# Gate statistics from TensorE's moments, and TensorE's experts 1 to 3 in a loop with register addresses

## The edit

The mean and variance of a row of gw = P P^T no longer come from gw. TensorE sums the moments of P over the tokens (a 49 x 49 matrix and a column of 49 sums), ScalarE scales and copies them, and TensorE multiplies each tile of P by them. VectorE forms mean and variance over all 1024 entries from that, without gw. Experts 1 to 3 of TensorE become a loop of three turns; W1 (the stationary operand) and W2 and the bias row (moving operands) are addressed by the loop's register. The order of the products is unchanged.

```diff
+            def up_product(k, c, done):
+                m = slice(512 * (k // HT % 2), 512 * (k // HT % 2) + 512)
+                split_product(PS[:, up_bank(k), :], (W1hi[:, c], W1lo[:, c], W1st[:, c]),
+                              tuple(X2[:, r, m] for r in range(4)), W1st[:, c]).then_inc(done, 1)
...
+            def up_steps_of(f, e, half):
+                for j in range(HT):
+                    k = 2 * HT + half * HT + j
+                    pe.wait_ge(s.h_act, STEPS * f + 2 * HT * e + half * HT + j - 3)
+                    up_product(k, bass.ds(e * HID + j * 128, 128), s.f1_done)
...
+                for n in range(TILES):
+                    mm(PS[0:64, 2, 0:GP], pg[:, n, 0:64], pg[:, n, 0:GP], start=n == 0, stop=n == TILES - 1)
+                for n in range(TILES):
+                    last = mm(PS[0:64, 2, GP:GP + 1], pg[:, n, 0:64], one_tile[:, 0:1], start=n == 0, stop=n == TILES - 1)
+                last.then_inc(s.moments_done, 1)
                 if f is not None:
                     for k in range(SOON, EARLY - len(AMID)):
                         up_step(f, k)
                 pe.wait_ge(s.pt_hi, 2 * (i + 1))
                 pe.wait_ge(s.pt_lo, 2 * (i + 1))
+                pe.wait_ge(s.moments_ready, i + 1)
+                for n in range(TILES):
+                    last = mm(PS[:, 6, n * 64:n * 64 + GP + 1], PT_B[0:64, n * 128:(n + 1) * 128], moments[:, :], start=True, stop=True)
+                last.then_inc(s.forms_done, 1)
...
+                def down_tiles(first_tile, slot, b2_at, w2_at):
+                    for k in range(4):
+                        if first_tile is not None:
+                            pe.wait_ge(s.y_acc, first_tile + k - 1)
+                        elif k >= 2:
+                            pe.wait_ge(s.y_acc, 4 * UNITS * f + k - 1)
+                        o = PS[:, 6 + k % 2, 0:CH]
+                        mm(o, ones16, b2_at, start=True, stop=False)
+                        for j in range(HT):
+                            tok = slice(k * 128, (k + 1) * 128)
+                            mm(o, h_hi[:, slot, j, tok], w2_at(j, 0), start=False, stop=False)
+                            mm(o, h_hi[:, slot, j, tok], w2_at(j, CH), start=False, stop=False)
+                            last = mm(o, h_lo[:, slot, j, tok], w2_at(j, 0), start=False, stop=j == HT - 1)
+                        last.then_inc(s.f2_done, 1)
+
+                def down_of(e, half):
+                    pe.wait_ge(s.h_lo_done, STEPS * f + 2 * HT * e + (half + 1) * HT)
+                    down_tiles(4 * UNITS * f + 8 * e + 4 * half, half, b2_rows[:, bass.ds(e * CH, CH)],
+                               lambda j, at: W2f[:, bass.ds(e * (HT * 2 * CH) + (j * 2 * CH + at), CH)])
...
                 down_proj(0)
-                for u in range(1, UNITS):
-                    if u + 1 < UNITS:
-                        for k in range((u + 1) * HT, (u + 2) * HT):
-                            up_step(f, k, free)
-                    if u == UNITS - 1 and before_last is not None:
-                        before_last()
-                    down_proj(u)
+                with pe.Fori(1, EXPERTS) as e:
+                    up_steps_of(f, e, 0)
+                    down_of(e - 1, 1)
+                    up_steps_of(f, e, 1)
+                    down_of(e, 0)
+                if before_last is not None:
+                    before_last()
+                down_proj(UNITS - 1)
...
# ScalarE
+                act.wait_ge(s.moments_done, i + 1)
+                nc.scalar.mul(moments[:, :], PS[0:64, 2, 0:GP + 1], S_P ** -2).then_inc(s.moments_ready, 1)
...
# VectorE
-                for n in range(TILES):
-                    dve.wait_ge(s.gw_ready, TILES * i + n + 1)
-                    last = v.bn_stats(gst[:, n, :], gw[:, n, 0:512])
-                settled(last)
-                for n in range(TILES):
-                    last = v.bn_aggr(gmv[:, n, :], gst[:, n, :])
+                dve.wait_ge(s.forms_done, i + 1)
+                forms = bank(6).rearrange("p (n c) -> p n c", n=TILES)
+                prod = scr[:, 0:TILES * GP].rearrange("p (n c) -> p n c", n=TILES)
+                settled(v.tensor_tensor(prod, forms[:, :, 0:GP], pg[:, :, 0:GP], ALU.mult))
+                settled(v.tensor_scalar(gmv[:, :, 0], forms[:, :, GP], S_P ** 2 / TOK, None, ALU.mult))
+                v.tensor_tensor(msq[:, :], gmv[:, :, 0], gmv[:, :, 0], ALU.mult)
+                settled(v.tensor_reduce(gmv[:, :, 1], prod, AX.X, ALU.add))
+                settled(v.scalar_tensor_tensor(gmv[:, :, 1], gmv[:, :, 1], S_P ** 2 / TOK, msq[:, :], ALU.mult, ALU.subtract))
+                last = v.tensor_scalar(gmv[:, :, 1], gmv[:, :, 1], 0.0, None, ALU.max)
                 last.then_inc(s.gate_stats, 1)
...
                 v.tensor_scalar(nthr[:, :], thr[:, TILES - ACT_TILES:TILES], -1.0, None, ALU.mult).then_inc(s.thr_ready, 1)
+                dve.wait_ge(s.gw_ready, TILES * (i + 1))
```

More of the change, by code:

```diff
@@ L117, in build @@
         W2hl = sb("W2hl", [128, EXPERTS * HT, 2 * CH], F16)
+        W2f = W2hl[:, :, :].rearrange("p a n -> p (a n)")
         Ahi = sb("Ahi", [128, 256], F16)
@@ L176, in build @@
         sg = sb("sg", [128, TILES, 2])
-        gst = sb("gst", [128, TILES, 6])
+        moments = sb("moments", [64, GP + 1], F16)
+        msq = sb("msq", [128, TILES])
         gmv = sb("gmv", [128, TILES, 2])
@@ L293, in build @@
             vg_done vg_evac v_hi_done v_lo_done gl_ready p_exp p_ready pt_done pt_hi pt_lo gw_done gw_ready
-            gate_stats gate_sd bad_ready bad_reduced
+            moments_done moments_ready forms_done gate_stats gate_sd bad_ready bad_reduced
             thr_ready act_counted under_sign under_ready under_used f1_done h_act h_hi_done h_lo_done f2_done y_acc
@@ L490, in split_product @@
                 return mm(o, both_rests, rr2, start=False, stop=True)
+            def up_product(k, c, done):
+                m = slice(512 * (k // HT % 2), 512 * (k // HT % 2) + 512)
+                split_product(PS[:, up_bank(k), :], (W1hi[:, c], W1lo[:, c], W1st[:, c]),
+                              tuple(X2[:, r, m] for r in range(4)), W1st[:, c]).then_inc(done, 1)
             def up_step(f, k, free=None):
                 u, j = k // HT, k % HT
-                e, m = u // 2, slice(512 * (u % 2), 512 * (u % 2) + 512)
+                e = u // 2
                 if k == EARLY and free is not None:
@@ L501, in up_step @@
                     pe.wait_ge(s.h_act, STEPS * f + k - 3)
-                c = slice(e * HID + j * 128, e * HID + (j + 1) * 128)
-                split_product(PS[:, up_bank(k), :], (W1hi[:, c], W1lo[:, c], W1st[:, c]),
-                              tuple(X2[:, r, m] for r in range(4)), W1st[:, c]).then_inc(s.f1_done, 1)
+                up_product(k, slice(e * HID + j * 128, e * HID + (j + 1) * 128), s.f1_done)
+            def up_steps_of(f, e, half):
[3 more added lines that the diff above has]
+                    up_product(k, bass.ds(e * HID + j * 128, 128), s.f1_done)
             def second_norm_T(f, m):
@@ L613, in down_proj @@
                     pe.wait_ge(s.h_lo_done, STEPS * f + (u + 1) * HT)
[L614 to L625, removed]
+                    down_tiles(4 * UNITS * f + 4 * u if u > 0 else None, u % 2, b2_rows[:, e * CH:(e + 1) * CH],
+                               lambda j, at: W2hl[:, e * HT + j, at:at + CH])
+                def down_of(e, half):
+                    pe.wait_ge(s.h_lo_done, STEPS * f + 2 * HT * e + (half + 1) * HT)
+                    down_tiles(4 * UNITS * f + 8 * e + 4 * half, half, b2_rows[:, bass.ds(e * CH, CH)],
+                               lambda j, at: W2f[:, bass.ds(e * (HT * 2 * CH) + (j * 2 * CH + at), CH)])
                 for k in range(early, 2 * HT):
@@ L703, in _ @@
             pe.wait_ge(s.gw_ready, TILES)
+            pe.wait_ge(s.gate_stats, 1)
             scores(0, 0)
@@ L710, in gates_done @@
                     pe.wait_ge(s.gw_ready, TILES * (i + 1))
+                    pe.wait_ge(s.gate_stats, i + 1)
                 def first_scores():
```

## The computation

```python
# attention, on the 1024 tokens of one image
gw = softmax(g @ W_gp)                      # 1024 x 49
gw = einsum('bng,bmg->bnm', gw, gw)         # 1024 x 1024
mask = keep_top_values(gw, 0.2)             # the 204 largest of each row
attn_weights = attn_scores * mask
attn_weights = attn_weights / (attn_weights.sum(-1) + 1e-8)
# experts: top 2 of 4, all four computed
h = gelu(einsum('bsd,edh->ebsh', x, w1) + b1[:, None, None, :])    # 192 -> 768
y = einsum('ebsh,ehd->ebsd', h, w2) + b2[:, None, None, :]         # 768 -> 192
out = einsum('bse,ebsd->bsd', masked, y)
```

## The kernel as it stood

| | us |
|---|---|
| median of 3 runs | 3557.72 (3556.62 to 3559.61) |
| the profiled execution's own time | 3557.53 |
| its span in the profile | 3555.4 |
| PE busy | 2927.1 (82%) |
| DVE busy | 2473.0 (70%) |
| ACT busy | 2052.0 (58%) |
| POOL busy | 1349.2 (38%) |
| one row statistic of gw, L1450, 8 for each image | 0.676 |
| 8 fp32 transposes, L665, in the chain | 0.87 |

### Its profile

How to read it: one execution, slowest core, us unless ns; L and a number is a source line. 1 busy time by engine, 2 the same in 40 slices (tenths; PEclk the granted TensorE clock), 3 DMA queues, 4 the chain that set the end, 5 groups by cost and what they waited for, 6 DMA issues and landing times.

```text
span 3555.4 us, 65921 instructions
## 1 busy us (share of the span) xinstructions
PE 2927.1 (82%) x22736; PEld 2070.5 (58%) x22736; DVE 2473.0 (70%) x6101; ACT 2052.0 (58%) x3419; POOL 1349.2 (38%) x1098
## 2 busy tenths in 40 slices
PE   1544878969989897978879799897979899898989
PEld 1423555746656576655656666575756666565757
DVE  5567767767776777767677677767777677767761
ACT  5233745828566583836548384665738385665744
POOL 0011442704435271523516144452616244352614
PEclk9667989989999998989989899999989999999999
DMA  9100000000000000000000000000000000000000
GB/s 208 32 19 1 1 17 5 1 20 1 20 2 19 2 1 20 1 19 2 1 20 1 20 1 20 2 20 2 1 20 1 20 1 20 2 18 3 1 10 10
DMA packets 26228, 52.27 MB, mean 15 GB/s; under 512 B 11505, under 2 KB 15249, under 8 KB 25810
## 3 DMA queue, kind: packets, MB, share of 16 engines
q1 hardware_dynamic: 15056, 40.16, 4.2%
q10 hardware_dynamic: 10754, 7.00, 0.9%
HBM read 33.78 MB, written 13.37 MB: 13 GB/s over the span
## 4 chain that ended last, share of the span: by engine, by line
PE 68%; DVE 11%; issue 8%; ACT 7%; DVEq 4%; DMA 1%; ACTq 1%; POOL 0%; POOLq 0%; SPq 0%
PE PS L624 7%; PE PS L623 7%; PE PS L622 7%; PE PS L486 6%; PE PS L487 6%; PE PS L488 6%; PE PS L489 6%; PE PS L490 6%; PE PS L665 3%; DVEq L1104 3%; PE PS L677 2%; PE PS L679 2%; PE PS L678 2%; ACT gw L898 2%; DVE xn L1314 2%
## 5 line engine op out<-in xcount | busy, mean ns | idle before, releaser
L1044 POOL TENSOR_TENSOR h_lo<-h,h_hi 128x512 f16<-128x512 f32 x768 | 867.2, 1168 | 568.1 <-ACT h_hi L931 568.0
L622 PE MATMUL PS<-W2hl,h_hi 128*128 128x192 f16 x3072 | 755.7, 246 | 0.0
L623 PE MATMUL PS<-W2hl,h_hi 128*128 128x192 f16 x3072 | 755.7, 246 | 0.0
L624 PE MATMUL PS<-W2hl,h_lo 128*128 128x192 f16 x3072 | 755.7, 246 | 0.0
L938 ACT ACTIVATE h<-PS,b_col 128x512 f32<-128x512 f32 x768 | 531.6, 694 | 233.4 <-PE PS L490 147.2
L1590 DVE SCALAR_TENSOR_TENSOR t<-PS,mg,t 128x192 f32<-128x192 f32 x512 | 211.8, 416 | 454.5 <-PE PS L624 348.2
L1490 DVE TENSOR_SCALAR_CACHE_REDUCE scr<-gw,PS 128x1024 f16<-128x1024 f32 x384 | 490.3, 1277 | 7.5
L1039 POOL TENSOR_TENSOR rstd<-rstd,half_exp 128x4 f32<-128x4 f32 x64 | 66.4, 1038 | 1045.3 <-DVE rstd L1308 1045.3
L931 ACT CAST h_hi<-h 128x512 f16<-128x512 f32 x768 | 462.5, 622 | 0.0
L971 ACT ACTIVATE E<-PS,negm 128x1024 f32<-128x1024 f32 x128 | 142.7, 1115 | 364.7 <-DVE negm L1602 364.5
L486 PE MATMUL PS<-X,W1hi 128*128 128x512 f16 x768 | 291.8, 380 | 50.3 <-ACT h L938 28.0
(11 more groups left out here) (354 smaller groups left out, 6388.4 us busy)
## 6 DMA issues: line engine op xcount, KB each, us to landing
x_main<-x SPq DMA_DIRECT2D x16, 512.0 KB, 4.4
out<-o_main SPq DMA_DIRECT2D x16, 512.0 KB, 3.4
gw<-x SPq DMA_DIRECT2D x8, 768.0 KB, 8.3
rem<-x SPq DMA_DIRECT2D x16, 256.0 KB, 4.4
out<-rem SPq DMA_DIRECT2D x16, 256.0 KB, 3.9
E<-x SPq DMA_DIRECT2D x4, 768.0 KB, 9.3
X<-x SPq DMA_DIRECT2D x4, 768.0 KB, 9.9
h_lo<-L_ffn_w ACTq DMA_DIRECT2D x2, 576.0 KB, 6.6
```

The lines of the kernel that those rows point to most:

```text
L622: mm(o, h_hi[:, u % 2, j, tok], W2hl[:, e * HT + j, 0:CH], start=False, stop=False)
L623: mm(o, h_hi[:, u % 2, j, tok], W2hl[:, e * HT + j, CH:2 * CH], start=False, stop=False)
L624: last = mm(o, h_lo[:, u % 2, j, tok], W2hl[:, e * HT + j, 0:CH], start=False, stop=j == HT - 1)
L1044: g.tensor_tensor(h_lo[:, u % 2, j, :], h32[:, k % 4, :], h_hi[:, u % 2, j, :], ALU.subtract).then_inc(s.h_lo_done, 1)
```

## On the chip

Change in run time: -1.1%.

The changed kernel takes 3519.62 us (median of 4 runs, 3518.08 to 3520.16) against 3558.21 us before: a ratio of 0.9891, 95% interval 0.9874 to 0.9908. That is 38.6 us faster, where 3600 us had been forecast.

The account below looks back on a forecast made before the run. It took TensorE to set the experts' pace, with ScalarE (20.14 of 22 us) and TensorE (19.03) busy in the gates. Sum: 3557.7 + 30 (loop, addresses) + 13 (gates) = 3601 us; predicted 3600, range 3545 to 3760.

Parts of the forecast that it names:

- The kernel takes some 202 us per image: Whole kernel: each image takes some 202 us, and the change acts on two stretches of it, gates and experts.
- The loop and its addresses, 30 us: TensorE's experts: three loop passes per image plus register arithmetic for addresses cost 1.9 us per image, 16 x 1.9 = 30 us.
- The added work in the gates, 0.8 us per image: Gates: TensorE's added products, about 1.5 us, half in idle time, cost 0.8 us per image, 16 x 0.8 = 13 us.
- What VectorE is spared in the experts, and an earlier threshold, buy nothing: Experts: TensorE sets the pace, busy 13.00 of 13 us against VectorE's 8.66, so neither brings any gain.
- The strongest way to the other side: Loop turns hide; shorter VectorE chain and smaller instruction stream save 1 us per image: 3542 us; faster by over 0.2%: 0.20.

## Looking back

### Why the prediction was wrong

The forecast was 3600 us (3545 to 3760), slower; measured were 3519.62 us, 1.1% faster. The main cause of the outcome is one that the forecast never named. The change gives the threshold search another first guess, from all 1024 entries of a row and not from 512. Where the search leaves a row of an image too far off, VectorE runs an exact pass, which takes off the row's largest entries eight at a time. In the kernel before four of the 16 images needed it, with the new guess only two. Each of the two that were spared had cost some 17 us, 34.0 together, with TensorE nearly idle (busy 3.71 of 22 us). With the pass left out of both kernels they took 3492.8 and 3490.4 us: 36.2 of the 38.6 us are gone. With the moments cut back to 512 entries and the rest of the change kept, the passes on both images were back and the kernel took 3545.5 us. It stayed 12.7 us under the kernel before: it kept the 4 us that image 0 gains, one pass had a step less, and some ordinary turns were up to 2 us shorter, for a reason that was not traced.

- **"The kernel takes some 202 us per image."** This is the step that failed. The forecast's sum was worked out on one ordinary image and multiplied by 16, and a changed first guess stood in it at nothing. The images of the kernel before were not alike: of the 15 distances between them eleven were 196 to 202 us, three 218 and one 214. The change altered which images are long, and nothing in one ordinary image can show that. The diff did: the guess's statistics feed a loop that has a data-dependent fallback behind it.
- **The loop and its addresses, 30 us.** Missed: no cost shows. With the loop alone the kernel took 3557.9 us, a ratio of 1.0 (0.9991 to 1.001) to the kernel before. The term came from VectorE's gap at the turn of its own loop, 2.96 us, taken as an upper bound for TensorE's. TensorE's branch holds its sequencer 0.22 us where it goes back, and the products go on 0.08 us apart across it. The part on addresses was right: for one line of down products, 36 register instructions of 0.046 us serve 144 products of an image, one for each address and unit, and stay within the 0.05 us per product that the forecast took as the sequencer's spare.
- **The added work in the gates, 0.8 us per image.** The net size was right, but it was given back. TensorE's added products take 2.3 us of its time, not the 1.5 forecast, but the path grew by less than half of that: from the last weighted values to the first gate product five ordinary images went from 37.8 to 38.5 us (medians). Yet VectorE's gap at the branch over the exact pass went from about 4.8 to about 3.7 us, for image 6 of the changed kernel 3.68, and the way from TensorE's output transposes to the weighted values from 14.3 to 13.4 us. The ordinary turn stayed at 201.4 us. By the Trainium skill, "Runtime: NRT & Kernel Launch", section "Instruction fetch mechanics", a taken branch to a target outside the loaded pages waits for a fetch of that page. The trace agrees as far as it goes: behind the taken branch over the whole pass VectorE's next instruction comes after 2.7 to 3.7 us, behind a branch that falls into it after 0.03 to 0.04 us, behind a taken one over a single tile's code after 0.13 to 0.51 us, and TensorE's loop of 489 traced instructions turns without a gap. The moments themselves are not what makes the gap 1 us shorter: the kernel before with VectorE's statistics over 1024 entries, which has no moments, has it at 3.6 us too. What does was not tried.
- **What VectorE is spared in the experts, and an earlier threshold, buy nothing.** Right in the images with experts: their turn didn't move with the moments alone (201.0 to 201.5 us), and in the changed kernel VectorE waits 4.36 us for TensorE's first down tile, where it waited 0.37. It missed image 0, where no experts hide VectorE; that image gave 4.8 us, and the stretch behind the last image's search took 2.2 us more. The forecast spoke of an earlier threshold, and not of another one.
- **The strongest way to the other side** had the direction, not the reason: it named 1 us off each image, and the ordinary image lost none. Its 3542 us lay below the range's own lower end of 3545.

What stays open is why just these rows fall short. Statistics over 512 entries sent images 1, 2, 6 and 7 to the exact pass in every kernel, moments over 1024 entries images 2 and 7, VectorE's own statistics over 1024 entries images 2, 7 and 13. That last kernel needed seven steps of the pass, as many as with 512 entries, so a fuller guess is not always the cheaper one. With other data the balance may come out another way.

### What to carry to other kernels

Before a change is costed on one turn of a loop, lay all turns side by side; if some are longer, find the branch that they take and ask whether the change feeds its condition. A change of the numbers that a search starts from can be worth more than all instructions it adds or removes. To tell the two apart, undo the numbers and keep the code, and make the branch untakeable in both kernels.

### What the runs showed of the hardware

TensorE's sequencer turned a loop of 489 traced instructions with a branch of 0.22 us without a gap in 192-column products at 0.08 us each, and made addresses at 0.046 us per register instruction. On VectorE the taken branch over the exact pass cost 2.7 to 3.7 us each time, and the way from one pass through the remaining tiles' branches took 6.49 us. VectorE's slack at the head of the experts was 0.37 us. With the moments it became 4.36 us and the ordinary image stayed at 201.4 us, though TensorE's added work and a shorter gap at the branch are in that turn too; with 5 us more of statistics the ordinary image took 3.4 us longer.
